# Edges counted on four groups of partitions, and one-hots turned for four chunks at once

## The diff under test

The 416 tiles are split in four quarters of 104. The count matmuls of quarter i write partitions 32i to 32i+24, in six PSUM banks of 20 tiles, and ScalarE instead of VectorE moves them to SBUF, once per bank. A bank is zeroed by a matmul ahead. The one-hots are made in two halves (60 and 44 tiles of every quarter), so that the counting of the first half can begin before the second. A reduction gives each group's total, and two matmuls with masks (made by ScalarE) give the sum of the groups ahead and the sum of all; the former is the first element of the scan, so that the 25 scans run over 105 elements on all partitions. In the send, the turned one-hots of four chunks, one of each quarter, are made by one instruction on 128 partitions, from four loads of block rows, each broadcast to 32 partitions; this is done for the first four chunks only, and the lookup matmuls read the group's partitions.

```diff
@@ -1824,80 +1824,124 @@
 
 def count_edges(nc, g, S):
 
-    B, T = S.blocks, S.in_tiles
+    B, T, NG = S.blocks, S.in_tiles, S.groups
+    R = 32
+    QT = T // NG
     CH = S.rank_half
-    NB = T // CH
+    NC = QT // CH
+    per_bank = 512 // B
+    halves = [(0, 3 * per_bank), (3 * per_bank, QT)]
+    banks = [(k, k * per_bank, min((k + 1) * per_bank, QT)) for k in range(-(-QT // per_bank))]
+    group = lambda k: slice(k * R, (k + 1) * R)
...
-        tile_counts = sb("early_tile_counts", [B, T, B])
-        ones = sb("early_ones", [B, T])
+        tile_counts = sb("early_tile_counts", [P, QT + 1, B])
+        ones = sb("early_ones", [P, QT + 1])
+        nothing = sb("early_zeros", [P, 512], BF16)
+        all_groups = sb("of_all_groups", [P, NG, R])
+        groups_before = sb("of_groups_ahead", [P, NG, R])
+        of_group = sb("edges_of_group", [P, B])
+        total = sb("edges_of_bucket", [P, B])
+        total_dst = sb("edges_of_block", [P, 1])
...
-        count_ps = ctx.enter_context(nc.psum_tensor("early_count_ps", [B, 2, 512], F32))
+        so_far = sb("edges_so_far", [P, NC + 1])
+        begun = sb("chunks_begun", [P, NC])
+        needed = sb("chunks_needed", [P, 1])
+        count_ps = ctx.enter_context(nc.psum_tensor("early_count_ps", [P, len(banks), 512], F32))
+        sum_ps = ctx.enter_context(nc.psum_tensor("group_sum_ps", [P, 512], F32))
...
 
+        @block.scalar
+        def _(act):
+            act.wait_ge(zeroed, 2)
+            for k in range(NG):
+                nc.scalar.activation(g.local[group(k), :], g.iota_part[group(k), :], ACT.Copy, bias=float(-k * R))
+                own = g.ident[group(k), group(k)]
+                for to in range(NG):
+                    nc.scalar.copy(all_groups[group(k), to, :], own)
+                    if to > k:
+                        nc.scalar.copy(groups_before[group(k), to, :], own)
+            nc.scalar.activation(ones[:, :], g.iota_free[:, 0:QT + 1], ACT.Copy, bias=1.0, scale=0.0).then_inc(masks, 1)
+            for n, (k, lo, hi) in enumerate(banks):
+                act.wait_ge(counted, n + 1)
+                nc.scalar.copy(tile_counts[:, 1 + lo:1 + hi, :].rearrange("p t a -> p (t a)"),
+                               count_ps[:, k, 0:(hi - lo) * B]).then_inc(copied, 1)
+
         @block.tensor
         def _(pe):
-            pe.wait_ge(hot, 2)
-            for n in range(NB):
-                if n >= 2:
-                    pe.wait_ge(copied, n - 1)
-                for j in range(CH):
-                    c = n * CH + j
-                    mm = nc.tensor.matmul(count_ps[:, n % 2, j * B:(j + 1) * B], dst_hot[:, c, :], g.src_hot[:, c, :],
-                                          start=True, stop=True)
+            pe.wait_ge(zeroed, 1)
+            for k, _, _ in banks:
+                nc.tensor.matmul(count_ps[:, k, :], nothing[:, 0:P], nothing[:, :], start=True, stop=True)
+            for n, (k, lo, hi) in enumerate(banks):
+                pe.wait_ge(hot, 2 if hi <= halves[0][1] else 4)
+                for t in range(lo, hi):
+                    for i in range(NG):
+                        c = i * QT + t
+                        mm = nc.tensor.matmul(count_ps[i * R:i * R + B, k, (t - lo) * B:(t - lo + 1) * B], dst_hot[:, c, :],
+                                              g.src_hot[:, c, :], start=True, stop=True, skip_group_check=True)
                 mm.then_inc(counted, 1)
+            pe.wait_ge(masks, 1)
+            pe.wait_ge(grouped, 1)
+            nc.tensor.matmul(sum_ps[:, 0:B], groups_before[:, :, :].rearrange("p k r -> p (k r)"), of_group[:, :],
+                             start=True, stop=False, skip_group_check=True)
+            nc.tensor.matmul(sum_ps[:, B:2 * B], all_groups[:, :, :].rearrange("p k r -> p (k r)"), of_group[:, :],
+                             start=False, stop=True, skip_group_check=True).then_inc(spread_out, 1)
             pe.wait_ge(found, 1)
             nc.tensor.transpose(turn_ps[0:1, 0:B], fullest[:, :], g.ident[0:B, 0:B])
-            nc.tensor.transpose(turn_ps[0:1, B:2 * B], needed[:, 1:2], g.ident[0:B, 0:B]).then_inc(turned, 1)
+            pe.wait_ge(summed, 2)
+            nc.tensor.matmul(turn_ps[0:1, R:2 * R], needed[:, :], all_groups[:, 0, :], start=True, stop=True,
+                             skip_group_check=True).then_inc(turned, 1)
 
         @block.vector
         def _(dve):
-            io = g.iota_free[:, 0:B].unsqueeze(1).broadcast_to([P, T, B])
-            for hots, blk in ((g.src_hot, g.src_blk), (dst_hot, g.dst_blk)):
-                nc.vector.tensor_tensor(hots[:, :, :], blk[:, :].unsqueeze(2).broadcast_to([P, T, B]), io,
-                                        ALU.is_equal).then_inc(hot, 1)
-            nc.vector.memset(ones[:, :], 1.0).then_inc(own, 1)
-            nc.vector.memset(g.counted[:, 0, :], 0.0)
-            for n in range(NB):
-                dve.wait_ge(counted, n + 1)
-                nc.vector.tensor_copy(tile_counts[:, n * CH:(n + 1) * CH, :].rearrange("b t a -> b (t a)"),
-                                      count_ps[:, n % 2, 0:CH * B]).then_inc(copied, 1)
-            dve.wait_ge(copied, NB)
-            dve.wait_ge(own, 1)
+            nc.vector.memset(nothing[:, :], 0.0).then_inc(zeroed, 1)
+            nc.vector.memset(groups_before[:, :, :], 0.0).then_inc(zeroed, 1)
+            for lo, hi in halves:
+                io = g.iota_free[:, 0:B].unsqueeze(1).unsqueeze(1).broadcast_to([P, NG, hi - lo, B])
+                for hots, blk in ((g.src_hot, g.src_blk), (dst_hot, g.dst_blk)):
+                    of = blk[:, :].rearrange("p (k t) -> p k t", k=NG)[:, :, lo:hi]
+                    nc.vector.tensor_tensor(hots[:, :, :].rearrange("p (k t) a -> p k t a", k=NG)[:, :, lo:hi, :],
+                                            of.unsqueeze(3).broadcast_to([P, NG, hi - lo, B]), io, ALU.is_equal).then_inc(hot, 1)
+            dve.wait_ge(copied, len(banks))
+            nc.vector.tensor_reduce(of_group[:, :], tile_counts[:, 1:QT + 1, :].rearrange("p t a -> p a t"), AX.X,
+                                    ALU.add).then_inc(grouped, 1)
+            dve.wait_ge(spread_out, 1)
+            nc.vector.tensor_copy(tile_counts[:, 0, :], sum_ps[:, 0:B]).then_inc(summed, 1)
+            nc.vector.tensor_copy(total[:, :], sum_ps[:, B:2 * B]).then_inc(load_ready, 1)
+            dve.wait_ge(summed, 1)
             for a in range(B):
-                nc.vector.tensor_tensor_scan(g.counted[:, 1:T + 1, a], ones[:, :], tile_counts[:, :, a], 0.0,
+                nc.vector.tensor_tensor_scan(g.counted[:, :, a], ones[:, :], tile_counts[:, :, a], 0.0,
                                              ALU.mult, ALU.add).then_inc(scanned, 1)
+            dve.wait_ge(load_ready, 1)
+            nc.vector.tensor_reduce(total_dst[:, :], total[:, :], AX.X, ALU.add).then_inc(load_ready, 1)
+            nc.vector.scalar_tensor_tensor(out=over[:, :], in0=g.ident[0:B, 0:B], scalar=-float(P - 1), in1=total[0:B, :],
+                                           op0=ALU.mult, op1=ALU.add).then_inc(load_ready, 1)
+            dve.wait_ge(load_ready, 3)
+            nc.vector.tensor_reduce(fullest[:, :], over[:, :], AX.X, ALU.max).then_inc(found, 1)
             dve.wait_ge(scanned, B)
-
-            nc.vector.scalar_tensor_tensor(out=over[:, :], in0=g.ident[0:B, 0:B], scalar=-float(P - 1), in1=g.counted[:, T, :],
-                                           op0=ALU.mult, op1=ALU.add).then_inc(load_ready, 1)
-            nc.vector.tensor_reduce(so_far[:, :], g.counted[:, 0:T + 1:CH, :], AX.X, ALU.add).then_inc(summed, 1)
-            dve.wait_ge(summed, 1)
-            nc.vector.tensor_scalar(begun[:, :], so_far[:, 0:NB], so_far[:, NB:NB + 1], 0.0,
+            nc.vector.tensor_reduce(so_far[:, :], g.counted[:, 0:QT + 1:CH, :], AX.X, ALU.add).then_inc(load_ready, 1)
+            dve.wait_ge(load_ready, 4)
+            nc.vector.tensor_scalar(begun[:, :], so_far[:, 0:NC], total_dst[:, 0:1], 0.0,
                                     ALU.is_lt, ALU.add, accum_out=needed[:, 0:1]).then_inc(summed, 1)
-            dve.wait_ge(summed, 2)
-            nc.vector.tensor_scalar(needed[:, 1:2], needed[:, 0:1], 1.0, None, ALU.max)
-            dve.wait_ge(load_ready, 1)
-            nc.vector.tensor_reduce(fullest[:, :], over[:, :], AX.X, ALU.max).then_inc(found, 1)
             dve.wait_ge(turned, 1)
             nc.vector.tensor_reduce(g.most[:, :], turn_ps[0:1, 0:B], AX.X, ALU.max)
-            nc.vector.tensor_copy(g.chunks[:, :], turn_ps[0:1, B:2 * B])
+            nc.vector.tensor_scalar(g.chunks[:, :], turn_ps[0:1, R:R + B], 1.0, None, ALU.max)
 
 
@@ -1925,8 +1969,8 @@
     def __init__(self, S, sb):
         B, T, C2 = S.blocks, S.in_tiles, 2 * S.rank_half
         self.keys = sb("keys", [P, 2, C2 * P])
-        self.blks = sb("blks", [B, 2, C2 * P])
-        self.hot_t = sb("hot_turned", [B, 2, C2 * P], BF16)
+        self.blks = sb("blks", [P, C2 * P])
```

(47 more changed lines are left out.)

## The computation

```python
src = src[argsort(dst)]; dst = sorted(dst)
# layer 0: ten hops
for _ in range(10):
    agg = segment_sum((h * norm_src[:, None])[src], dst, n)
    h = 0.9 * (agg * norm_dst[:, None]) + 0.1 * h0
x = _layernorm(x + h)
x = _layernorm(x + layer1(x, edge_index, edge_weight, eps))            # one weighted sum over edges
x = _layernorm(x + layer2(x, edge_index, edge_attr_3, ...))            # three attention layers
x = _layernorm(x + layer3(x, edge_index, edge_weight, theta_f, theta_b))  # three weighted propagations
```

## Baseline

| what | value |
|---|---|
| time, median of 3 runs | 2977.84 us (2976.91 to 2981.77) |
| time of the profiled execution | 2981.99 us |
| its span | 2978.7 us, mean granted TensorE clock 0.906 |
| PE, DVE, ACT, POOL busy | 2433.1, 2071.0, 837.5, 608.2 us |
| the two early one-hots on DVE (L1873) | 11.0 us each |
| tensor_reduce of 128x650 f32 (L2096) | 829 ns |
| last scan ends, g.chunks written (L1900) | 124.4 us, 126.6 us |
| first sent index (L2108), first send of GpSimd (L2055) | 150.4 us, 150.9 us |
| sends of GpSimd (L2055) | 416, mean 1,025 ns busy |
| 92 to 116 us | DVE 24.00 us busy, PE, ACT and POOL 0.00 |
| 240 to 320 us | DVE 72.69 of 80 us busy, POOL 62.99, PE 10.32, ACT 0.00 |
| 720 to 760 us | DVE 38.82 of 40 us busy, ACT 34.71, POOL 0.00 |
| 760 to 800 us | DVE 25.56 of 40 us busy, ACT 5.12, POOL 0.00 |

### Profiler output for the unedited kernel

One profiled execution on the slowest core, in us unless ns is written; L12 is line 12 of the kernel. 1 busy time (PEld: TensorE's weight loads), 2 busy tenths in 40 slices (PEclk: granted clock), 3 DMA queues, 4 the chain that ended last, 5 costly groups with the idle time before them and its releaser, 6 DMA issues. The chain is left out here.

```text
span 2978.7 us, 85138 instructions
## 1 busy us (share of the span) xinstructions
PE 2433.1 (82%) x31930; PEld 2178.5 (73%) x31931; DVE 2071.0 (70%) x5236; ACT 837.5 (28%) x2424; POOL 608.2 (20%) x1022
## 2 busy tenths in 40 slices
PE   2011388888799999976799999899998999987997
PEld 2011387888799999962599999899997999982443
DVE  6899899999644444431588888688887889883002
ACT  0000288888200000000333334334333343330000
POOL 0077777773000000000011111111112001000000
PEclk7555599999999999988799999899999999998998
DMA  1245366666200000038333335233332333328665
GB/s 50 74 151 164 117 215 231 227 226 228 74 2 2 2 2 2 2 149 359 132 132 113 120 130 196 87 123 130 130 109 100 132 130 130 130 78 364 283 259 211
DMA packets 119302, 409.16 MB, mean 137 GB/s; under 512 B 33004, under 2 KB 58408, under 8 KB 96808
## 3 DMA queue, kind: packets, MB, share of 16 engines
q1 hardware_dynamic: 48978, 312.82, 28.0%
q10 hardware_dynamic: 56806, 92.10, 8.6%
q0 software_dynamic: 13312, 1.30, 0.6%
HBM read 312.37 MB, written 93.79 MB: 136 GB/s over the span
## 5 line engine op out<-in xcount | busy, mean ns | idle before, releaser
L2906 PE MATMUL e_z_ps<-e_weighted_hot,e_edge 128*128 128x128 f32 x3900 | 555.3, 284 | 29.4 <-PE e_edge_ps L2892 15.7
L3109 DVE TENSOR_SCALAR e_weighted_hot<-iota_free,att_dst_loc,e_attention 128x128 f32<-128x128 f32 x1950 | 563.7, 350 | 0.5
L2886 PE MATMUL e_edge_ps<-e_node_parts,e_hot_in 128*128 128x128 bf16 (+1 forms) x5850 | 542.5, 221 | 10.3 <-POOLq L3075 10.3
L2906 PEld LDWEIGHTS e_z_ps<-e_weighted_hot,e_edge 128*128 128x128 f32 x3900 | 480.8, 193 | 40.9 <-issue 23.9
L2889 PE MATMUL e_edge_ps<-e_node_parts,e_hot_in 128*128 (+1 forms) x5850 | 492.4, 194 | 0.0
L2055 POOL DMA_INDIRECT bucket_slots<-sent_rec,sent_index x416 | 426.5, 1025 | 271.6 <-DVE sent_index L2108 145.1
L2886 PEld LDWEIGHTS e_edge_ps<-e_node_parts,e_hot_in 128*128 128x128 bf16 x5850 | 396.1, 99 | 20.6 <-POOLq L3075 11.7
L2981 ACT COPY e_edge<-e_edge_ps 128x256 f32<-128x256 f32 (+1 forms) x525 | 187.3, 357 | 720.0 <-DVE e_scored L3096 643.1
L2889 PEld LDWEIGHTS e_edge_ps<-e_node_parts,e_hot_in 128*128 128x128 bf16 x5850 | 359.0, 98 | 0.1
L2354 PE MATMUL chip_hop_ps<-fast_parts_even,counts_on_chip 128*128 128x192 bf16 x3125 | 262.6, 248 | 24.7 <-DVE fast_parts_even L2372 13.2
L2354 PEld LDWEIGHTS chip_hop_ps<-fast_parts_even,counts_on_chip 128*128 128x128 bf16 x3125 | 260.2, 98 | 27.1 <-issue 23.7
(11 more groups left out here) (329 smaller groups left out, 3241.5 us busy)
## 6 DMA issues: line engine op xcount, KB each, us to landing
e_hot_in<-hot_rows SPq DMA_DIRECT2D x75, 1664.0 KB, 6.6
last_rows<-weight_rows SPq DMA_DIRECT2D x32, 1600.0 KB, 16.2
by_weight_rows<-weight_rows SPq DMA_DIRECT2D x25, 1600.0 KB, 22.0
hot_rows<-build_hot_out ACTq DMA_DIRECT2D x150, 256.0 KB
weight_rows<-build_w_out ACTq DMA_DIRECT2D x150, 256.0 KB
last_early_rows<-weight_rows SPq DMA_DIRECT2D x21, 1600.0 KB, 17.8
send_keys<-key_rows SPq DMA_DIRECT2D x16, 1664.0 KB
e_attr_in<-attr_cols SPq DMA_DIRECT2D x75, 224.0 KB, 6.9
```

The source lines that it names most:

```text
L2886: nc.tensor.matmul(place[:, D:3 * D], hot_at(r, 0, j), of(j if j < B else b, k, slice(D, 3 * D)), start=(t % 2 == 0 and k == 0), stop=Fals ...
L2906: mm = nc.tensor.matmul(z_ps[:, r, 0:P], edge[:, q, t, :], weighted[:, q, t, :], start=(q == 0 and t == 0), stop=(4 * q + t == J - 1))
L3109: ins = nc.vector.tensor_scalar(weighted[:, q, t, :], g.iota_free[:, :], w.dst_loc[:, bass.ds(tile, 1)], att[:, q, t:t + 1], ALU.is_equal, ...
```

## Timing with the edit

The edit saved 1.8% of the run time.

The changed kernel takes 2925.56 us (2924.49 to 2926.40, 4 runs) against 2977.38 us (2976.61 to 2981.77, 4 runs) beside it: a ratio of 0.9823, 95% interval 0.9806 to 0.984, or 51.8 us less. That is clear of the scatter of the runs, inside the range and 7.6 us above the forecast.

What follows compares the result with a forecast made beforehand. The prediction took VectorE's instruction chain up to the end of the send as the bound. Net 40 us from the counting and about 20 us from the send gave 2978 - 60 = 2918 us, range 2908 to 2937 us in 8 cases of 10.

Steps and rivals of the forecast that it cites:

- The main cause: Up to the end of the send: VectorE, one instruction after the other, bounds the kernel; shortening its work gives net 60 us.
- The counting: Counting step ahead of the send: shorter scans 34.6 us less, evictions and matmuls about 10 us less, additions charged; net 40 us.
- the 176 matmuls left behind the one-hots: Counting step: 176 of 416 matmuls stay behind the one-hots, some 6.1 us, and one eviction; about 10 us less.
- The reduction: Counting step: an added reduction over 2,600 elements, charged at about 3 us.
- the 2 us charged: Counting step: two added matmuls, two copies and some small steps, about 2 us.
- The send: Send: 16 turned one-hots of 1.94 us become 4, 23.3 us less on VectorE; with load waits about 20 us gained.
- the 3 us foreseen: Send, first remaining chunk: 3 us charged for loading 1,664 KB of blocks beside 1,664 KB of keys.
- 1 us or less for each of these chunks: Send, the three chunks after the first: 1 us or less charged for their larger block loads.
- catch the sends: Build against GpSimd's sends: slack falls from some 27 to about 4 us and holds; otherwise the gain shrinks towards 40 us.
- The later stages only shift: Stages after the build: they only shift, so the sum is 2978 - 60 = 2918 us.
- The forecast way to a slower kernel: Later TensorE-bound stages: granted clock lower by 3% over some 2,200 us, giving about 2985 us; slower had chance 0.02.
- The chance of 0.02 for an unchanged time: Whole kernel: time stays the same, chance 0.02, beside 0.96 for faster and 0.02 for slower.

Runs made afterwards that it cites:

- the counting alone: Changed kernel with the send's turned one-hots made chunk by chunk on 25 partitions from 325 KB loads, as before the change: 2936.09 us against 2978.86 us, ratio 0.9855.
- the old send: Send as before the change, one turned one-hot per chunk on 25 partitions; traced twice in the kernel before and once with the counting alone (2936.09 us).
- all eight traces: Two of the kernel before, two of the changed one, one each with old send, matmuls group after group, wait ahead of the build, scans four times over.

## Review

### Why the prediction was right, and where its sizes were off

The forecast was 2918 us, the time is 2925.56 us against 2977.38 us before.

**The main cause held.** The kernel is faster because VectorE has less to do before the build can start. VectorE's chain of instructions ahead of the build bounds the kernel there, and it became 60.3 us shorter (last index at 284.0 us instead of 344.3 us). Most of that is the counting on four groups of partitions: with the counting alone the kernel took 2936.1 us against 2978.9 us, 42.8 us less, and the send's part brought the other 9 us or so. Within the counting the scans matter most: 25 scans of 105 elements took 12.0 us, 25 of 416 took 47.1 us, 35.1 us less. Making the short scans four times over, 36.2 us more of them, cost 33.5 us of time. A scan is paid by its length (1.88 us for 416 elements, 0.48 us for 105) and not by its partitions (25 before, 128 after).

**The counting was mis-sized by 5.7 us.** Foreseen were 40 us; the traces show 45.7 us. The step that failed took the 176 matmuls left behind the one-hots at 35 ns each, 6.1 us. They took 1.64 us. Issued one group of partitions after the other, the same 176 took 3.80 us. So 2.2 us of the error come from writing the four groups in turn, where matmuls overlap. The other 2.3 us lay in the price, which was read from short batches of 13 with an eviction behind each. The Trainium skill says this of the overlap in "TensorEngine Tiling (Array Packing)", section Key Properties: different tiles of the array load weights and multiply in parallel. The trace agrees, 9.3 ns against 21.6 ns a matmul. The reduction went the other way: foreseen at 3 us, it took 4.8 us, or 1.85 ns an element with a step of 25 elements in its input. The price had been taken from one over contiguous elements (829 ns for 650, 1.28 ns each). Between the end of the one-hots and the scans lay 17.7 us before (59.5 to 77.25 us) and 8.6 us after (58.8 to 67.5 us). The rest of the 5.7 us is small: about 1.4 us less for the steps around the scans than the 2 us charged, 0.5 us more from the scans, and 0.7 us by which the changed kernel's trace reached the counting earlier.

**The send was mis-sized the other way, by 5.4 us.** Foreseen were 20 us; at the last index it was 14.6 us. Twelve one-hots less brought 21.9 us over twelve chunks, where twelve times 1.94 us had been put at 23.3 us. But in the first four chunks 1,664 KB of blocks now stand in the queue ahead of 1,664 KB of keys. The first index came 3.5 us later than it would have, near the 3 us foreseen. The next three chunks lost 3.8 us, with waits for keys of 0.2, 1.0 and 2.3 us in them. The forecast had named 1 us or less for each of these chunks and then left it out of its 20 us.

**That the build started 60 us earlier, as forecast, is luck.** It started at 289.0 us instead of 349.1 us, 60.1 us earlier, because 5.7 us too little in one term and 5.4 us too much in the other cancel.

**The build didn't catch the sends**, and with more room than foreseen. The forecast left 4 us of slack, since the sends were to start 37 us earlier and the build 60 us. The sends started 42 us earlier and ended 59.4 us earlier, at 644.4 us, so that the last block of the build still began 45.5 us behind them (43.3 us before). The missing step was GpSimd itself: each turned one-hot on VectorE held up the send beside it, which took 2.4 us instead of 0.97 us. Before, 15 of 416 sends were so long; in the changed kernel 3 are. With the 16 one-hots put back, on 25 partitions each, 15 were long again, and the mean went from 982 back to 1,028 ns. Whenever such a send began, it ended 0.83 to 0.85 us after the one-hot did (the first of all 1.06 us), so it stood still until the one-hot was done. The Trainium skill names a cause that fits in "SBUF — State Buffer", section Who interferes with whom: a tensor_scalar of VectorE in a two-port mode and GpSimd exclude each other for the whole instruction. The trace agrees in that the send waits for the whole one-hot; that the port is what it waits for was not tried separately.

**"The later stages only shift" is the step that failed, by 4 to 8 us.** 60.1 us at the build became 56.4 us at the end of the traces and 51.8 us between the medians; 4.6 us of that difference are there because the traced execution of before was that much above its median. What follows the start of the build has the same work everywhere, but not the same length: 2633.3 and 2635.0 us in two traces of the changed kernel, 2629.6 and 2627.6 us in two of the kernel before, with scatter in the build (408.6 to 415.0 us over all eight traces), the hops (521.6 to 527.2 us) and what lies behind them (1665.6 to 1672.0 us). In the first traces of the two kernels the build took 2.9 us longer than before, the hops 2.6 us longer, and what lies behind them 1.8 us less.

Why is open. The changed kernel with 14.5 us of idle work (four more multiplications) put ahead of the build took only 11.6 us longer, 2937.1 us, and 2629.3 us from the build on, much as with the old send and a build that starts at the same time (2628.5 us). That speaks against the new send. But with the short scans made four times over the build started at 325.4 us and 2632.3 us followed, and all three traces with the old send took less than 2630 us, against one of five with the new. So the new send isn't excluded, nor is plain scatter: one of eight timed executions of the changed kernel took 2914.48 us, 10 us less than any other, and single executions of the kernel before lay between 2972.5 and 2986.6 us. The mean granted clock in the build is 0.93 to 0.94 in all these traces and explains none of it at that resolution.

The forecast way to a slower kernel, a granted clock lower by 3% in the TensorE-bound stages, didn't come: the first traces of both kernels show 0.93 in the build and 1.00 in the hops, and behind the hops no stretch of 200 us or more in which the two differ by more than 0.01. The chance of 0.02 for an unchanged time was too small if a change of less than 2% counts as none: the measured change is 1.8%, and most of the forecast's own range lies below 2%.

### What to carry to other kernels

A scan or a small eviction that uses 25 of 128 partitions is worth cutting along the scanned axis into groups of partitions: the scans shrank by the number of groups, and a reduction, two mask matmuls and two copies (6.2 us here) joined them again. When one instruction serves four chunks, its loads for all four come first, and the first chunks wait behind them; price that wait from the bytes queued ahead of it. And of 60 us saved ahead of 2,630 us of untouched work, expect some microseconds of scatter and loss: read the gain at the stage and at the end separately.

### What the runs showed of the hardware that was not expected

- Matmuls of 128x25 that write four groups of 32 output partitions in turn took 9.3 ns each, on one group after the other 21.6 ns (176 in 1.64 and in 3.80 us).
- A 1.95 us tensor_scalar from f32 to bf16 on VectorE stretched the indirect DMA instruction beside it on GpSimd from 0.97 to 2.4 us, also when it ran on 25 partitions only; twelve fewer of them brought the end of the sends some 17 us (12 times 1.43 us) nearer to their start.
- Each held-up instruction of GpSimd ended 0.83 to 0.85 us after the end of that tensor_scalar (the first of all 1.06 us), whether it had begun 0.25 or 1.7 us after the tensor_scalar.
- A tensor_reduce over 2,600 f32 elements with a step of 25 took 4.80 us, 1.85 ns an element; one over 650 contiguous elements took 829 ns, 1.28 ns an element.
- A scan over 416 f32 elements with a step of 25 took 1.88 us on 25 partitions, one over 105 took 0.48 us on 128: 4.5 and 4.6 ns an element.
